# Forming the last two steps' T parts within the visit that uses them, in a fused graph layer

## The edit

Each visit forms the T parts and splits of its own last two steps. The second visit (v = 1) forms only the group of pair 16, now at steps 6 to 11 instead of 2 to 5; visits 2 to 14 form one group each as before, whose place and pair are two lower; the last visit forms one. The loads of the pairs on the SyncE queue are numbered accordingly: the first is for visit 2, and there is one for the last visit. The thresholds of GpSimd's last loads stand as they were, and are reached one visit later.

```diff
         def later_group(v, c):
-            slots = slice(2 * c, 2 * c + 2) if isinstance(c, int) else bass.ds(2 * c, 2)
-            return Group(slots, x_later, sums[:, 0:2], (pairs_reloaded, v * 16),
-                         v + (FIRST_SPLITS - 1), v + (FIRST_FORMED - 1), products(v, 1, PRODUCTS))
+            slots = slice(STEPS - 2, STEPS) if isinstance(c, int) and c == 0 else (
+                slice(2 * c - 2, 2 * c) if isinstance(c, int) else bass.ds(2 * c - 2, 2))
+            return Group(slots, x_later, sums[:, 0:2], (pairs_reloaded, v * 16 - 16),
+                         v + (FIRST_SPLITS - 2), v + (FIRST_FORMED - 2),
+                         v * (STEPS * PRODUCTS) + (2 - STEPS) * PRODUCTS)
...
             def load_pairs(v):
-                if v == 1:
+                if v == 2:
                     wait_formed(FIRST_FORMED - 1, FIRST_SPLITS - 1)
                 else:
-                    wait_formed(FIRST_FORMED + v - 1, FIRST_SPLITS + v - 1)
-                sp.dma_start(raw_tiles(x_later), columns(pair_of(v, STEPS), 2)).then_inc(pairs_reloaded, 16)
+                    wait_formed(FIRST_FORMED + v - 2, FIRST_SPLITS + v - 2)
+                sp.dma_start(raw_tiles(x_later), columns(pair_of(v, STEPS - 2), 2)).then_inc(pairs_reloaded, 16)
...
-            for v in range(1, FIRST + 2):
-                load_pairs(v)
-                if v == 1:
-                    sp.dma_start(u_sb[:, :, :], u_t_halves).then_inc(u_loaded, 16)
-                if v <= FIRST:
-                    spill(v - 1)
+            load_pairs(2)
+            sp.dma_start(u_sb[:, :, :], u_t_halves).then_inc(u_loaded, 16)
+            for v in range(1, FIRST + 1):
+                spill(v - 1)
                 if v == 1:
...
+                else:
+                    load_pairs(v + 1)
...
-                if c < LAST - 2:
+                if c < LAST - 1:
                     load_pairs(c + FIRST + 2)
...
-                    if after_plain:
-                        if t == 2:
-                            split_blocks(first_group(group_of(STEPS)))
-                        if t == 4:
-                            split_sums(first_group(group_of(STEPS)))
...
-            visit(1, later_group(1, 1), after_plain=True)
+            visit(1, first_group(group_of(STEPS)), after_plain=True)
...
-            visit(VISITS - 1, c_done=LAST - 1, c_free=(projected, (LAST - 1) * TILES), last=True)
+            visit(VISITS - 1, later_group(VISITS - 1, LAST), c_done=LAST - 1, c_free=(projected, (LAST - 1) * TILES), last=True)
```

More of the change, by code:

```diff
@@ L978, in visit @@
                         count_edges(v, c, t)
[L979 to L985, removed]
                     if group is not None:
@@ L1013, in _ @@
             plain_visit()
-            visit(1, 1, later_group(1, 1), after_plain=True)
+            visit(1, 1, first_group(group_of(STEPS)), after_plain=True)
             with dve.Fori(2, CHUNKS) as c:
@@ L1020, in _ @@
                 visit(c + FIRST, c, later_group(c + FIRST, c), c_done=c - 1)
-            visit(VISITS - 1, LAST, c_done=LAST - 1, last=True)
+            visit(VISITS - 1, LAST, later_group(VISITS - 1, LAST), c_done=LAST - 1, last=True)
             finish_last_visit()
```

## The computation

```python
def _L0_gnn_ref(x, adj, U):
    a = adj.astype(jnp.float32)                       # adj: (8192, 8192) of 0 and 1
    deg = jnp.sum(a, axis=0)
    agg = jnp.einsum('ji,jd->id', a, x) / deg[:, None] # x: (8192, 256) float32
    return jax.nn.relu(jnp.einsum('id,kd->ik', agg, U))
x = _layernorm(x + _L0_gnn_ref(x, adj, U), axis=-1)
```

## The kernel as it stood

| | before |
|---|---|
| median of 3 runs | 902.17 us (901.77 to 902.62) |
| profiled execution, own time | 901.89 us |
| its span | 899.9 us |
| PE (TensorE matmul) busy | 890.4 us, 99% |
| DVE (VectorE) busy | 808.0 us, 90% |
| ACT (ScalarE) busy | 657.2 us, 73% |
| mean granted TensorE clock | 0.998 |

### Profiler output for the unedited kernel

The page is one execution under the profiler, slowest core; times in us unless marked ns, Lnnn a source line. Parts: engine busy times, 40 slices in busy tenths (PEclk is TensorE's granted clock), DMA queues, the critical chain, the costliest instruction groups (busy, mean ns, idle before and its releaser), DMA issues. The chain is left out here.

```text
span 899.9 us, 12821 instructions
## 1 busy us (share of the span) xinstructions
PE 890.4 (99%) x3968; PEld 732.6 (81%) x3968; DVE 808.0 (90%) x1177; ACT 657.2 (73%) x889; POOL 209.0 (23%) x293
## 2 busy tenths in 40 slices
PE   8999999999999999999999999999999999999997
PEld 7888888888888888888888888888888888888875
DVE  4879999898989989898989999998999999989897
ACT  6977667776667767766667787777867878778684
POOL 6312212131222212131222113122131131211301
PEclk9999999999999999999999999999999999999999
DMA  9999989899898979899797998999989999899871
GB/s 139 176 151 164 127 116 121 99 115 117 112 121 109 121 108 118 83 136 121 109 121 92 125 168 103 142 138 128 151 125 133 156 108 148 136 124 147 100 186 59
DMA packets 100001, 113.67 MB, mean 126 GB/s; under 512 B 6832, under 2 KB 95664, under 8 KB 98800
## 3 DMA queue, kind: packets, MB, share of 16 engines
q0 software_dynamic: 73584, 81.02, 86.7%
q1 hardware_dynamic: 26224, 31.86, 11.4%
q10 hardware_dynamic: 144, 0.13, 0.0%
HBM read 297.53 MB, written 16.78 MB: 349 GB/s over the span
## 5 line engine op out<-in xcount | busy, mean ns | idle before, releaser
L526 PE MATMUL acc<-s_ring,t_parts 128*128 128x512 f32 x3332 | 783.4, 394 | 0.7 <-ACT s_ring L600 0.5
L526 PEld LDWEIGHTS acc<-s_ring,t_parts 128*128 128x128 f32 x3332 | 624.0, 188 | 135.6 <-DVE s_ring L812 3.9
L812 DVE TENSOR_TENSOR s_ring<-edges 128x1536 fp32r<-128x1536 uint8 x238 | 417.5, 1754 | 51.8 <-PE acc L526 42.3
L600 ACT ACTIVATE s_ring<-edges 128x1024 fp32r<-128x1024 uint8 x238 | 251.4, 1057 | 168.7 <-DVE edges L806 99.6
L298 POOL DMA_DIRECT2D edges<-adj x255 | 185.0, 747 | 587.9 <-DVE deg_bytes L821 440.8
L592 ACT ACTIVATE s_ring<-edges 128x1024 fp32r<-128x1024 uint8 x254 | 265.8, 1047 | 10.1 <-DMA edges<-adj 6.0
L821 DVE TENSOR_TENSOR deg_bytes<-deg_bytes,edges 128x512 uint16 (+1 forms) x256 | 107.4, 420 | 2.4
L806 DVE TENSOR_TENSOR edges<-edges 128x1024 uint16<-128x1024 uint16 x128 | 87.6, 685 | 2.4 <-DMA edges<-adj 1.7
L641 ACT ACTIVATE x_raw<-rows,neg_mean 128x256 f32<-128x256 f32 x56 | 28.5, 509 | 44.5 <-DVE neg_mean L912 44.4
L461 PE MATMUL acc<-s_ring,t_parts 128*128 128x512 f32 x192 | 49.5, 391 | 1.5 <-ACT s_ring L592 1.5
L461 PEld LDWEIGHTS acc<-s_ring,t_parts 128*128 128x128 f32 x192 | 35.8, 188 | 9.7 <-ACT s_ring L592 2.4
(11 more groups left out here) (87 smaller groups left out, 355.9 us busy)
## 6 DMA issues: line engine op xcount, KB each, us to landing
edges<-adj POOLq DMA_DIRECT2D x255, 256.0 KB, 11.2
c_first<-c_sb SPq DMA_DIRECT2D x8, 1024.0 KB, 3.8
x_raw<-x SPq DMA_DIRECT2D x14, 512.0 KB, 10.6
x_raw<-x SPq DMA_DIRECT2D x56, 128.0 KB, 7.2
c_sb<-c_first POOLq DMA_DIRECT2D x14, 512.0 KB, 7.4
out<-rows SPq DMA_DIRECT2D x56, 128.0 KB, 5.9
x_raw<-x POOLq DMA_DIRECT2D x5, 512.0 KB, 15.5
c_sb<-x POOLq DMA_DIRECT2D x4, 512.0 KB, 16.9
```

The lines of the kernel that those rows point to most:

```text
L526: done = nc.tensor.matmul(acc[b][:, :], t_parts[:, place_of(v, t), part * PRODUCTS + f, :], moving(v, t)[:, s, :], start=(t == 0 and part ...
L600: nc.scalar.activation(moving(v, t)[:, S1:A22 + 1, :], edges[:, slot, 2:5:2, :], ACT.Copy).then_inc(converted, 1)
L812: nc.vector.tensor_tensor(moving(v, t)[:, S3:S4 + 1, :], edges[:, slot, 1:4, :], edges[:, slot, 0:3, :], ALU.subtract).then_inc(subtracted, 1)
```

## On the chip

New time over old: 0.9988, so close to no change.

The changed kernel takes 901.55 us, median of 22 runs (900.31 to 901.80), against 902.75 us for the kernel before in the same comparison (22 runs, 901.36 to 903.09). The ratio is 0.9988, with a 95% interval of 0.9982 to 0.9993: faster by 1.2 us, a small difference but clear of noise. The profiled execution took 900.31 us, its span is 898.3 us.

What follows compares the result with a forecast made beforehand. TensorE was taken to bound the kernel before and after, busy 890.4 of 899.9 us. Adding 1.2 us at the sweep, less up to 0.5 us in the second visit, gave +0.8 us: 903.0 us, range 901.5 to 904.9.

Steps and rivals of the forecast that it cites:

- within 0.2%: Whole kernel: the time changes by no more than 0.2% either way, chance 0.70.
- outside the second and the last visit the pace stays as it was: Other visits: the sum gave them no term, only +1.2 us at the sweep and up to 0.5 us off the second visit.
- The way to the other side: Step 12's delay is absorbed before the sweep, second and nearby visits run closer to the rest's pace: about 901.4 us.
- Second visit, a gain of up to 0.5 us: Second visit: at best TensorE's small loss comes back, 0.229 against 0.226 us per matmul, about 0.5 us.
- the departing group ends no wait of TensorE: Second visit: near 3.7 us of VectorE work and two ScalarE copies leave, none ending a TensorE wait there.
- Last visit, a loss of most of 1.2 us: Last visit: the 1.22 us split at step 11 adds most of 1.2 us to TensorE's wait for ScalarE in the sweep.
- VectorE stands idle: Last visit, steps 6 to 11: VectorE's 0.80 us wait for TensorE gives room to absorb sums and first split.
- The transfers of x come a little later, with time left: Last visit: the last transfers of x come a little later but still behind the last edges, with time left.

## Review

### Why the prediction was wrong

The forecast was 903.0 us, 0.8 us slower than the kernel's time then known, with a range of 901.5 to 904.9 us and "within 0.2%" as the likeliest case. The time moved the other way, by 1.2 us, from 902.75 to 901.55 us. It stayed within 0.2% and just inside the range, but that is luck: the direction was wrong, and the term that made it so was not in the sum.

**The main cause of the measured outcome is a side effect of shorter code, not the moved work.** A visit is one pass of the kernel over 16 steps for one chunk of columns; the second visit is visit 1. In visits 2 to 7 VectorE runs a loop whose vector instructions are the same before and after the change. Before, one addition at the start of each turn began 0.13 us late behind the same wait (0.36 us in the first turn), and TensorE waited for what follows it: 1.17 us over six visits. The change took six of VectorE's records out ahead of the loop, and that delay was gone. Six memsets of one column put at the start of the changed VectorE program, where the engine is idle, brought it back: those visits took 1.04 us more, and the kernel 902.58 us, ratio 0.9999 to before (0.9990 to 1.0009). Three such memsets in the kernel before, and nothing else, took 1.14 us off those visits and gave 901.42 us, ratio 0.9985 (0.9975 to 0.9995), the whole gain without the change.

**The step that failed: outside the second and the last visit the pace stays as it was.** The sum had terms for those two only and put the rest at nothing without a reason; visits 2 to 7 became 1.17 us shorter. The way to the other side that the prediction named, 901.4 us, is close to the measured time, but by another road: it supposed that the last visit's delay is absorbed, which it wasn't, and that the visits near the second one gain a little, without a cause for it. The stretch behind the second visit ran 214 matmuls in 48 us instead of 212.

**Second visit, a gain of up to 0.5 us: right in kind, too small.** It was 0.88 us (51.653 to 50.773 us). The prediction said that the departing group ends no wait of TensorE. It did: the loads of TensorE's weights stood 1.3 us for VectorE's subtractions in three places of that visit, and in none after. With the group formed twice there the changed kernel took 51.654 us for that visit again. The estimate came from the mean distance of matmuls in two stretches, 0.229 against 0.226 us. Over a visit's 224 matmuls that is 0.6 us and not 0.5, and the stretch taken as the measure was itself slowed by the loop's delay.

**Last visit, a loss of most of 1.2 us, put into the sum as 1.2: right in kind and near in size.** It was 0.97 us. The last split of 1.22 us stands ahead of a mean that ScalarE waits for, ScalarE comes later to the conversions of the last two steps, and TensorE stands twice for them, 0.64 us each, instead of once for 0.54 us. With that group left out the kernel took 900.22 us and the visit had its old length. The slack is less simple than "VectorE stands idle", though: with the split one step earlier, where it does, the kernel took 902.02 us and step 12 of the last visit 5.48 instead of 5.21 us. The row behind the split was then stored later, and ScalarE waited 1.31 us for that store.

**The transfers of x come a little later, with time left: nothing in the traces speaks against it.** TensorE's waits in the last visit are for ScalarE, and ScalarE's long one is for VectorE's mean. A run with the later transfers alone wasn't made.

The terms are -0.88 us (second visit), +0.97 us (last visit), -1.17 us (loop) and -0.12 us in visit 9, together -1.20 us. The moved work by itself is worth +0.09 us, nothing that could be measured. Visit 9's 0.12 us is not isolated: a ScalarE conversion starts 0.34 us after its wait before the change and 0.06 us after it, again with the same work and with three ScalarE records fewer ahead. It goes with ScalarE's program and not with VectorE's: in the four profiles in which the conversion stands at place 319 of ScalarE's records (the kernel before, also with memsets on VectorE, and the one with the group formed twice) visit 9 took 58.55 to 58.56 us, and in the four in which it stands at 316, 58.43 us. That is the same kind of effect by its looks, but no run moved ScalarE's code alone. Open too is the start: up to the second visit the four kernels with two groups' work in that visit took 66.1 to 66.2 us in their profiles and the four others 65.8 to 65.9 us, one profile each. If that were lasting, 0.3 to 0.4 us more would belong to the change; the interval of the ratio (0.6 to 1.6 us faster) allows it.

### What to carry to other kernels

When a change moves a kernel by a tenth of a per cent, compare the pace of parts that it doesn't touch first. If they moved, put a few idle instructions ahead of the loop: should that give or take the same time, the change's own merit is what remains. Here it can't be told from nothing (ratio 0.9999, 0.9990 to 1.0009).

Before work is moved into a visit, follow every engine that hands on to the bottleneck through the steps behind it, with the stores whose places are used again, and not only the idle time of the engine that gets the work: 1.22 us of work put where VectorE had 0.8 us free made ScalarE later than before.

A wait shorter than the overlap of two matmuls shows in no idle time of TensorE. The distances between the starts of the same matmul in successive visits show it to 0.01 us.

### What the runs showed of the hardware

Code placement has a price on VectorE. Places are counted in the profile's records of that engine, from 0, the turns of a loop once. An addition at place 191, in a loop, came 0.36 us late the first time and 0.13 us late in each further turn; moved to 185, 192 or 194 it was on time. A subtraction at place 447, in code that runs once, started 0.43 us behind the record of its wait, and 0.07 us behind it when it stood at 442, 448 or 450. With the program one instruction longer, the branch of a second loop stood at place 703 and was late by 0.35 us at first and 0.12 us in each later turn, while at 702 it was on time. The three places are 256 apart. Not every record at such a place costs as much: a register record at place 191 was late by 0.17 us in the first turn and a 1.76 us subtraction by 0.12 us, and both by 0.01 us at most later. The two that were late in each turn were the addition, before which VectorE stood idle, and the branch. The Trainium skill, page "Runtime: NRT & Kernel Launch", section "Instruction fetch mechanics", says that the sequencer refills its instructions in blocks of 256, and that "The cost of crossing a 16 KiB boundary is one DMA tail-bump, mostly hidden." The distance of 256 agrees with that; of the cost, this case shows the part that is not hidden, up to 0.37 us at a first crossing and 0.12 to 0.13 us at each further one within a loop. That these places are block boundaries is inferred from the distance and not seen directly in a trace.
